# One block for the last layer's routing and low-rank adapters

## The edit

`route` and `lora` become one block, `adapters`. TensorE issues the logits, the low-rank products and the base products of six batches in one row before it waits for the gate weights; base and adapter products of seven batches have accumulators of their own. GpSimd multiplies the bias by the gate once and adds it to x; VectorE's separate bias add is gone. The transposed low-rank values are copied by ScalarE. SyncE stores each batch when its x is done. (The bias, which was added to the product and then multiplied by the gate, is multiplied first.) The code of `route` is removed.

```diff
-def route(nc, core, tag, kind, A, xT, gates, before_it, y=None):
...
-def lora(nc, core, tag, A, x, gate, xn, xnT, gates, before):
...
+def adapters(nc, core, tag, A, x, gate, xT, y_out, before_it):
     ps, ident = core["ps"], core["ident"]
...
+    E, R, TOP = 8, 4, 2
     ER = E * R
+    LOGITS, LOW = 0, 7
     with ExitStack() as c:
         sb = lambda n, s: c.enter_context(nc.sbuf_tensor(f"{tag}_{n}", s, FP32))
         sem = lambda n: core["phases"].sem(f"{tag}_{n}")
+        wr, before = sb("wr", [P, KD, E]), sb("before", [TQ, E, E])
         wl, left, right, bias = sb("wl", [P, KD, D]), sb("left", [P, KD, ER]), sb("right", [ER, D]), sb("bias", [TQ, D])
...
+        core["phases"].ask(tag, [(wr[:], A["wr"].rearrange("(k p) n -> p k n", p=P)), (before[:], A["before"].partition_broadcast(TQ)),
+                                 (wl[:], A["wl"].rearrange("(k p) n -> p k n", p=P)), (left[:], A["left"].rearrange("(k p) n -> p k n", p=P)),
+                                 (right[:], A["right"]), (bias[:], A["bl"].partition_broadcast(TQ))])
+        before_it()
+        logits, top = sb("logits", [TQ, B, E]), sb("top", [TQ, B])
+        greater, equal, rank = sb("greater", [TQ, B, E, E]), sb("equal", [TQ, B, E, E]), sb("rank", [TQ, B, E])
+        shifted, exps, picked = sb("shifted", [TQ, B, E]), sb("exps", [TQ, B, E]), sb("picked", [TQ, B, E])
+        total, inv, weight = sb("total", [TQ, B]), sb("inv", [TQ, B]), sb("weight", [TQ, B, E])
+        low, lowT, bias_gated = sb("low", [TQ, B, ER]), sb("lowT", [ER, N]), sb("bias_gated", [TQ, D])
+        logits_ready, low_ready, steps, exp_asked, exp_ready = sem("logits_ready"), sem("low_ready"), sem("steps"), sem("exp_asked"), sem("exp_ready")
+        weight_ready, low_scaled, lowT_ready, lowT_copied = sem("weight_ready"), sem("low_scaled"), sem("lowT_ready"), sem("lowT_copied")
+        out_ready, bias_ready, biased, x_done, stored = sem("out_ready"), sem("bias_ready"), sem("biased"), sem("x_done"), sem("stored")
         block = core["phases"].block(c)
+
+        @block.sync
+        def _(sp):
+            for b in range(B):
+                sp.wait_ge(x_done, b + 1)
+                sp.dma_start(y_out[b], x[:, b, :]).then_inc(stored, 16)
+            sp.wait_ge(stored, 16 * B)
+
+        @block.gpsimd
+        def _(pool):
+            nc.gpsimd.tensor_scalar(bias_gated[:], bias[:], gate, None, ALU.mult).then_inc(bias_ready, 1)
+            pool.wait_ge(bias_ready, 1)
+            for b in range(B):
+                nc.gpsimd.tensor_tensor(x[:, b, :], x[:, b, :], bias_gated[:], ALU.add).then_inc(biased, 1)
         @block.tensor
         def _(pe):
             for b in range(B):
                 for k in range(KD):
...
+                    last = nc.tensor.matmul(ps[0:TQ, LOGITS, b * E:(b + 1) * E], xT[:, k, b * TQ:(b + 1) * TQ], wr[:, k, :], start=k == 0, stop=k == KD - 1)
+            last.then_inc(logits_ready, 1)
+            for b in range(B):
+                for k in range(KD):
+                    last = nc.tensor.matmul(ps[0:TQ, LOW, b * ER:(b + 1) * ER], xT[:, k, b * TQ:(b + 1) * TQ], left[:, k, :], start=k == 0, stop=k == KD - 1)
             last.then_inc(low_ready, 1)
+            def base(b):
+                for k in range(KD):
+                    nc.tensor.matmul(ps[0:TQ, 1 + b % 7, 0:D], xT[:, k, b * TQ:(b + 1) * TQ], wl[:, k, :], start=k == 0, stop=False)
+
+            def turn(half):
+                for b in range(4):
+                    last = nc.tensor.transpose(ps[0:ER, LOGITS, b * TQ:(b + 1) * TQ], low[:, 4 * half + b, :], ident[0:TQ, 0:TQ])
+                last.then_inc(lowT_ready, 1)
+
+            def adapted(b):
+                nc.tensor.matmul(ps[0:TQ, 1 + b % 7, 0:D], lowT[:, b * TQ:(b + 1) * TQ], right[:], start=False, stop=True).then_inc(out_ready, 1)
+
+            for b in range(B - 2):
+                base(b)
             pe.wait_ge(low_scaled, 1)
...
+            turn(0)
+            base(B - 2)
+            pe.wait_ge(lowT_copied, 1)
+            turn(1)
+            for b in range(4):
+                adapted(b)
             pe.wait_ge(lowT_copied, 2)
...
+            for b in range(4, B):
+                if b == B - 1:
+                    pe.wait_ge(x_done, 1)
+                    base(b)
+                adapted(b)
+
+        @block.scalar
+        def _(act):
+            act.wait_ge(exp_asked, 1)
+            nc.scalar.activation(exps[:], shifted[:], ACT.Exp).then_inc(exp_ready, 1)
+            for i in range(2):
+                act.wait_ge(lowT_ready, i + 1)
+                nc.scalar.activation(lowT[:, i * HALF:(i + 1) * HALF], ps[0:ER, LOGITS, 0:HALF], ACT.Copy).then_inc(lowT_copied, 1)
         @block.vector
         def _(dve):
+            chain = Chain(dve, steps)
             v = nc.vector
+            dve.wait_ge(logits_ready, 1)
+            chain.step(v.tensor_copy(logits[:], ps[0:TQ, LOGITS, 0:B * E].rearrange("p (b e) -> p b e", e=E)))
+            chain.step(v.tensor_reduce(top[:], logits[:], AX.X, ALU.max))
+            v.tensor_tensor(shifted[:], logits[:], bcast(top[:], 2, E), ALU.subtract).then_inc(exp_asked, 1)
+            ranks(nc, chain, logits[:], before[:], E, greater[:], equal[:], rank[:])
+            chain.step(v.tensor_scalar(picked[:], rank[:], TOP - 0.5, None, ALU.is_lt))
+            dve.wait_ge(exp_ready, 1)
+            chain.step(v.tensor_reduce(total[:], exps[:], AX.X, ALU.add))
+            chain.step(v.reciprocal(inv[:], total[:]))
+            chain.step(v.tensor_tensor(picked[:], exps[:], picked[:], ALU.mult))
+            v.tensor_tensor(weight[:], picked[:], bcast(inv[:], 2, E), ALU.mult).then_inc(weight_ready, 1)
             dve.wait_ge(low_ready, 1)
...
+            dve.wait_ge(weight_ready, 1)
+            v.tensor_tensor(low[:].rearrange("p b (e r) -> p b e r", r=R), ps[0:TQ, LOW, 0:B * ER].rearrange("p (b e r) -> p b e r", e=E, r=R),
+                            bcast(weight[:], 3, R), ALU.mult).then_inc(low_scaled, 1)
             for b in range(B):
                 dve.wait_ge(out_ready, b + 1)
...
                 dve.wait_ge(biased, b + 1)
...
+                v.scalar_tensor_tensor(x[:, b, :], ps[0:TQ, 1 + b % 7, 0:D], gate, x[:, b, :], ALU.mult, ALU.add)\
+                    .then_inc(x_done, 1)
...
             normal = lambda: layernorm_all(nc, core, "l7a", x, xn, xT=xnT, settle=True)
-            routing = lambda: route(nc, core, "r3", "top2", {**const, **sub("L3_ffn_", dict(wr="gate_w"))}, xnT, gates, normal)
-            lora(nc, core, "f3", sub("L3_ffn_", dict(wl="W_lin", bl="b_lin", left="left", right="right")), x, gate(7), xn, xnT, gates, routing)
-        if add is not None:
-            layernorm_all(nc, core, "partial", x, xn, add=add)
-        with ExitStack() as c2:
-            stored = core["phases"].sem("stored")
-            block = core["phases"].block(c2)
-
-            @block.sync
-            def _(sp):
-                sp.dma_start(y_out.rearrange("b t d -> t b d"), x[:]).then_inc(stored, 16)
-                sp.wait_ge(stored, 16)
+            adapters(nc, core, "f3", {**const, **sub("L3_ffn_", dict(wr="gate_w", wl="W_lin", bl="b_lin", left="left", right="right"))},
+                     x, gate(7), xnT, y_out, normal)
```

More of the change, by code:

```diff
@@ L2261, in sparse_experts @@
         core["phases"].run_ahead(block, False)
-def lora(nc, core, tag, A, x, gate, xn, xnT, gates, before):
+def adapters(nc, core, tag, A, x, gate, xT, y_out, before_it):
     ps, ident = core["ps"], core["ident"]
-    E, R = 8, 4
+    E, R, TOP = 8, 4, 2
     ER = E * R
+    LOGITS, LOW = 0, 7
     with ExitStack() as c:
@@ L2272, in lora @@
         sem = lambda n: core["phases"].sem(f"{tag}_{n}")
+        wr, before = sb("wr", [P, KD, E]), sb("before", [TQ, E, E])
         wl, left, right, bias = sb("wl", [P, KD, D]), sb("left", [P, KD, ER]), sb("right", [ER, D]), sb("bias", [TQ, D])
-        low, lowT, part = sb("low", [TQ, B, ER]), sb("lowT", [ER, N]), sb("part", [TQ, 2, D])
-        core["phases"].ask(tag, [(wl[:], A["wl"].rearrange("(k p) n -> p k n", p=P)), (left[:], A["left"].rearrange("(k p) n -> p k n", p=P)),
-                           (right[:], A["right"]), (bias[:], A["bl"].partition_broadcast(TQ))])
@@ L2277, in lora @@
-        before()
-        low_ready, low_scaled, lowT_ready, lowT_copied = sem("low_ready"), sem("low_scaled"), sem("lowT_ready"), sem("lowT_copied")
-        out_ready, biased, x_done = sem("out_ready"), sem("biased"), sem("x_done")
-        block = core["phases"].block(c)
+        core["phases"].ask(tag, [(wr[:], A["wr"].rearrange("(k p) n -> p k n", p=P)), (before[:], A["before"].partition_broadcast(TQ)),
+                                 (wl[:], A["wl"].rearrange("(k p) n -> p k n", p=P)), (left[:], A["left"].rearrange("(k p) n -> p k n", p=P)),
+                                 (right[:], A["right"]), (bias[:], A["bl"].partition_broadcast(TQ))])
@@ L2285, in _ @@
                 for k in range(KD):
```

(32 more changed lines are left out.)

## The program it belongs to

```python
def _L3_ffn_ref(hidden_states, W_lin, b_lin, gate_w, left, right):
    # hidden_states: layer-normed x; left (8, 256, 4), right (8, 4, 256), TOP_K = 2
    x = hidden_states.reshape(-1, d_in)
    scores = jax.nn.softmax(x @ gate_w.T, axis=-1)
    weights, idx = jax.lax.top_k(scores, TOP_K)
    base = x @ W_lin.T + b_lin
    t = jnp.einsum('nd,nkdr->nkr', x, left[idx])
    out_k = jnp.einsum('nkr,nkro->nko', t, right[idx])
    lora = jnp.sum(weights[..., None] * out_k, axis=1)
    return (base + lora).reshape(bsz, seq, -1)
...
x = x + jnp.tanh(g_ffn[3]) * _L3_ffn_ref(_layernorm(x, axis=-1), ...)
```

## Where the time went without the edit

| | before |
|---|---|
| median of 3 runs | 1948.24 us (1941.53 to 1948.53) |
| profiled execution | 1941.35 us, span 1939.5 us |
| TensorE busy | 1587.9 us, 82% of the span |
| VectorE / ScalarE / GpSimd busy | 52% / 38% / 25% |
| last block of attention ends (VectorE) | 1876.4 us |
| `route`'s first matmul starts | 1886.27 us |
| `lora`'s last matmul ends | 1932.7 us |
| VectorE's last update of x ends | 1933.65 us |
| base product of one batch, four matmuls 128x256, granted clock 0.50 | 1.98 us |
| adapter product of one batch, two matmuls of 32 rows, same clock | 1.12 us |
| the same kind of four 128x256 matmuls in the attention (L856), clock near full | 1.12 us |
| GpSimd: bias added to a batch of x (L813); gate times bias (L810) | 0.725 us; 0.92 us |
| VectorE: bias add on a batch (L2316); update of x (L2318) | 0.42 us; 0.48 us |

### One profiled run, no edit

The page is one execution under the profiler, slowest core; times in us unless marked ns, Lnnn a source line. Parts: engine busy times, 40 slices in busy tenths (PEclk is TensorE's granted clock), DMA queues, the critical chain, the costliest instruction groups (busy, mean ns, idle before and its releaser), DMA issues. The chain is left out here.

```text
span 1939.5 us, 32051 instructions
## 1 busy us (share of the span) xinstructions
PE 1587.9 (82%) x11558; PEld 1133.6 (58%) x11558; DVE 1015.8 (52%) x2006; ACT 744.1 (38%) x1778; POOL 487.9 (25%) x502
## 2 busy tenths in 40 slices
PE   0999999998486782999789999948876991799977
PEld 0455555555354461676689999935654771566654
DVE  3555565554556325666675554446763225455552
ACT  1245344444155131666443333326651220354440
POOL 0432333231010201201067635652102002432210
PEclk9999999999798695999799999969995996999985
DMA  3900000000050112000255422233316002000000
GB/s 125 311 22 9 9 7 2 1 1 1 23 181 10 47 49 64 18 25 10 78 169 166 140 89 65 62 100 99 104 42 214 28 22 73 25 17 17 10 11 19
DMA packets 70190, 119.58 MB, mean 62 GB/s; under 512 B 11284, under 2 KB 55892, under 8 KB 68568
## 3 DMA queue, kind: packets, MB, share of 16 engines
q1 hardware_dynamic: 57944, 90.10, 14.7%
q0 software_dynamic: 6048, 21.93, 3.5%
q10 hardware_dynamic: 6048, 5.51, 0.8%
HBM read 101.92 MB, written 30.54 MB: 68 GB/s over the span
## 5 line engine op out<-in xcount | busy, mean ns | idle before, releaser
L1040 DVE TENSOR_REDUCE a_nmax<-ps 112x2 f32<-112x750 f32 x192 | 171.2, 933 | 114.2 <-PE ps L874 71.8
L961 ACT ACTIVATE a_probs<-ps,a_nmax 112x375 f32<-112x375 f32 x384 | 188.8, 590 | 12.1 <-DVE a_nmax L1040 12.1
L891 PEld LDWEIGHTS ps<-ident,a_probs 112*125 112x125 f32 x1152 | 145.7, 191 | 65.9 <-issue 45.4
L891 PE MATMUL ps<-ident,a_probs 112*125 112x112 f32 x1152 | 173.3, 287 | 1.1 <-ACT a_probs L961 1.1
L223 PE MATMUL ps<-ident,xn 112*128 112x112 f32 x144 | 29.2, 398 | 162.1 <-DVE xn L183 150.6
L968 ACT ACTIVATE a_probsT<-ps 125x336 f32<-125x336 f32 x192 | 76.3, 448 | 138.3 <-PE ps L891 138.3
L223 PEld LDWEIGHTS ps<-ident,xn 112*128 112x128 f32 x144 | 26.1, 227 | 165.9 <-DVE xn L183 153.9
L1674 PE MATMUL ps<-e_up_high,e_x_high 128*128 (+2 forms) x336 | 111.8, 333 | 3.9 <-DVE e_h L1916 3.9
L874 PE MATMUL ps<-a_kT,a_qm 32*112 32x375 f32 x768 | 89.2, 534 | 28.4 <-ACT a_probs L961 23.6
L1675 PE MATMUL ps<-e_up_low,e_x_high 128*128 (+2 forms) x336 | 108.2, 322 | 0.0
L1676 PE MATMUL ps<-e_up_high,e_x_low 128*128 (+2 forms) x336 | 108.1, 322 | 0.0
(11 more groups left out here) (436 smaller groups left out, 3550.7 us busy)
## 6 DMA issues: line engine op xcount, KB each, us to landing
e_w<-in_L_ffn_W SPq DMA_DIRECT2D x16, 1024.0 KB, 9.4
e_w<-in_L_ffn_w SPq DMA_DIRECT2D x16, 512.0 KB, 8.1
e_x_tile<-sorted_x SPq DMA_DIRECT2D x32, 256.0 KB, 2.8
e_up_raw<-in_L_ffn_W POOLq DMA_DIRECT2D x5, 1364.0 KB, 6.5
a_cT<-in_ctxT SPq DMA_DIRECT2D x16, 375.0 KB, 3.0
sorted_x<-in_zeros SPq DMA_DIRECT2D x1, 5504.0 KB, 33.2
sorted_y<-in_zeros SPq DMA_DIRECT2D x1, 5504.0 KB, 49.4
e_up_raw<-in_L_ffn_W SPq DMA_DIRECT2D x4, 1364.0 KB, 6.7
```

Of the source, the lines that this page charges most:

```text
L891: last = nc.tensor.transpose(ps[0:KT, TURN[at % 2], t * TQ:(t + 1) * TQ], probs[:, at % 8, t * KT:(t + 1) * KT], ident[0:TQ, 0:TQ])
L961: nc.scalar.activation(probs[:, (4 * i + j) % 8, :], ps[0:TQ, j, 0:CK], ACT.Exp, bias=nmax[:, i % 8, j:j + 1]).then_inc(exped, 1)
L1040: nc.vector.tensor_reduce(nmax[:, i % 8, 2 * pair:2 * pair + 2], ps[0:TQ, 2 * pair:2 * pair + 2, 0:CK], AX.X, ALU.max, negate=True).then_i ...
```

## Timing with the edit

Run time went down by 1.2%.

The changed kernel takes 1924.54 us (median of 4 runs, 1915.15 to 1927.64) against 1948.12 us of the kernel before (median of 4, 1941.53 to 1948.53). The ratio is 0.9879, with a 95% interval of 0.9838 to 0.9919: 23.6 us faster. The profiled execution took 1923.18 us, its span is 1921.4 us.

A forecast was written before the change was run, and what follows sets the result against it. TensorE's products, with waits for VectorE, then one store bound the last 53 us; waits, bias and store give 10.3 us (1938 us), the clock another 6.7 us, together 17 us, to 1931 us; range 1924 to 1942 us.

The forecast's parts named there:

- three standstills of TensorE gone: Kernel end: waits for ranking 5.84 us, scaled low-rank values 0.52 us and their copy 1.24 us vanish, 7.6 us.
- products at a higher clock: Kernel end: clock rises near the end of the base-product row, saving 6.7 us of later TensorE work; chance 60%.
- bias add and store at the end: After the last product: last bias add of 0.42 us leaves the path, batchwise stores save about 2.3 us.
- the time of the rise: Row of six base products: clock expected to rise near the end of its 11.9 us of 128-row products.
- the ratio: TensorE work after the rise: 1.12 to 1.98 us for one base product, saving 43% of 15 us.
- the attention stage that served as the example of a rise: Attention stage: clock went from 0.50 to 0.95 by 780 us after some 14 us of 128-row products with gaps.
- The store: Kernel end: seven of eight new stores hide behind products, saving about 2.3 us, block boundary included.
- The bias: Kernel end: GpSimd's adds take the last 0.42 us bias add off the path; the other seven were already hidden.

## Afterwards

### Why the kernel became faster, and where the forecast missed

**The main cause is TensorE's clock.** It gave 12 to 16 us of the 27 us that the end of the kernel lost; the standstills of TensorE gave 7.6 us and the batchwise store 3 us. In the kernel before, every batch had a base product of 128 rows and then an adapter product of 32 rows, and the granted clock stayed at 0.50 (1.2 GHz) through 25 us of them. The change puts six base products in one row, and the clock goes to 1.00 (2.4 GHz) in it. With the old order put back in the new block, the ranking still hidden, the kernel is only 8 us faster than before (ratio 0.9959) and not 23.6 us (0.9879), and the clock stays at 0.50 although TensorE is busy 24.83 of 25 us. With the order of the change, but the wait of TensorE for the gate weights (6.1 us) put back, the clock rises and the kernel is 18.5 us faster (0.9905). That the 32 rows are what holds it down is shown by widening the adapter product to 128 rows: in the kernel before, with nothing else changed, the clock rose, the stretch from the first logits product to the end of the kernel went from 53.2 to 42.4 us, and the whole kernel became 16 us faster (0.9917); in the new block with the old order the stretch went from 43.5 to 31.9 us. The widening gives 128 rows to the weight load as well as to the product; which of the two matters was not told apart.

The Trainium skill, "TensorE: Matmul & The Clock Gate", Part 1, gates the clock by how busy the array has been and lets a sustained busy stretch bring it to 2.4 GHz. The six base products agree with that; the 25 us at 99% busy and 0.50 do not, and there the measurement decides: time in which the profile shows TensorE busy was not enough.

**Where the time went**, between the two profiles, in the stretch from the first logits product to the end of the kernel: 53.2 us before, 25.9 us after, 27.3 us less. These are differences of the two profiles' rows.

| part | forecast | measured |
|---|---|---|
| three standstills of TensorE gone | 7.6 us | 7.6 us |
| products at a higher clock | 6.7 us | 15.7 us (38.8 us of products took 23.1 us) |
| bias add and store at the end | 2.7 us | 4.0 us |

**The standstills: right.** The forecast was that the ranking (5.84 us), the scaling (0.52 us) and the copy (1.24 us) would all hide behind queued products, and the chain of work that ends the changed kernel shows products back to back, without a wait.

**The clock: right in kind, too small.** The forecast was that the clock rises within the row of six base products, with a chance of 60%, and it came in all four kernels profiled with this order: the changed one, and those with the standstill, the single store and the bias on VectorE put back. The size, 6.7 us, was wrong in two terms. First the time of the rise: I put it near the end of the 11.9 us of base products, and it came 4 us after their start in the changed kernel's profile and 5 to 6 us after it in the three others. So the row itself took 7.1 us in the changed kernel's profile, a gain of 4.8 us for which the forecast had nothing. Second the ratio: I took 1.12 to 1.98 us, 0.57, from four matmuls at each clock. The 1.12 us belong to four matmuls that stand by themselves, 1.98 us to four in a row, so the two were not alike. In a row at the high clock a base product took 0.87 us and a 32-row adapter product 0.46 us (3.20 us for seven), 1.33 us together, against 3.10 us at the low clock: 0.43. The 14.7 us of work behind the row took 6.5 us, a gain of 8.2 us. (43% of 15 us is 6.5 us, not the 6.7 us of the sum. And the attention stage that served as the example of a rise, 14 us of 128-row products, had 1.6 us of 32-row products just ahead of it.) One part of the 15.7 us can't be put down to the change: the logits took 3.53 us in the changed kernel's profile and 6.1 us in all others, 2.6 us less, for the clock happened to be up there. Without this, the clock term is 13.1 us in that profile; with the one store put back and with the bias put back the products took 26.6 and 26.3 us, which gives 12.2 and 12.5 us.

**The store: undersized.** I expected 2.3 us, with the end of a block in it, from a load of one batch's size (3.0 us against 5.0 us). With one store of 896 KB put back, what follows the last product was 5.8 us instead of 2.8 us, so the batchwise store is worth 3.0 us, and the block boundary ahead of the old store was another 0.5 us. Eight stores did not run one after another, each with its full time: the last of them landed 2.3 us after the last update.

**The bias: the term held, its reason failed.** I wrote that seven of eight bias adds were hidden anyway and that only the last, 0.42 us, leaves the path. As a difference from the kernel before that holds (0.42 us of its 6.8 us behind the last product). But the seven were hidden at the low clock alone, where a batch's products took 3.10 us and VectorE's two operations 0.90 us. At the high clock seven adapter products come within 3.3 us, and VectorE would have set the pace: with its bias add put back, the stretch from the first adapter product to the last update grew from 5.5 to 7.6 us. The move to GpSimd is worth 2.1 us because the clock rose. It slows the ranking beside it (1.10 us for an operation of 0.69 us), which the queued products hide. The Trainium skill, "GPSIMD Engine Reference", section 8, says that GpSimd shares its interfaces to SBUF with VectorE, which contend where VectorE's instruction has two inputs in SBUF. The trace agrees: with GpSimd idle this two-input operation took 0.69 us again, and a reduction with one input took 0.22 us with GpSimd busy or idle.

**The whole.** The forecast was 1931 us within 1924 to 1942 us, and the kernel took 1924.5 us, at the lower edge. The interval of the ratio reaches from 1917 to 1932 us, so that it fell inside the range was partly luck. The missing 6 us are the clock term above all: 6.7 us forecast, 12 to 13 us measured in three profiles, the luck of the logits left out.

### What to carry to other kernels

When a stretch runs at half clock though TensorE is busy, look at how many rows its matmuls use: one narrow product in three held 2.4 GHz back here for 25 us, and grouping the full products was worth some 15 us (the stretch took 43.5 us without it and 25.9 us with it, of which 2.6 us are the logits' luck); filling the narrow one up to 128 rows by repeating its data was worth 11 us. Price a clock change by the pace in a row of instructions, not by the time of a group that stands alone, and then ask which engine behind TensorE can't keep up with the new pace. In a kernel whose clock transitions vary, compare the stretch that changed by itself, and the whole by several runs.

### What the runs showed that I had not expected

- The clock also falls while TensorE is busy. In the run with the standstill put back it dropped from 1.00 to 0.50 around 1921 us, some 3 us into a row of 32-row adapter products, and the last base product took 2.05 us instead of 1.12 us. In the changed kernel's profile it dropped near 1898.3 us, 2.9 us into the logits, with TensorE busy without a break.
- Another kind of stretch stayed at half clock under full load. In the run with the bias on VectorE the logits and low-rank products, 128 rows deep with results 8 and 32 columns wide, kept TensorE busy without a break for 11.9 us at 0.50, and the clock rose 5 us into the base products behind them. No run here changes these products, so why they stayed at 0.50 is open.
- The same instructions of the last attention took 252.1 us in two profiles (before, and before with 128 rows) and 258.8 to 260.7 us in the other six. In the window below the clock was already 1.00 in the profile before and still 0.50 in the one after, where it rose near 1680 us. First the row of before, then the row of after:

```profile
1661.00:1667.00 6.00, 4.28 (x12) 1.74 (x10) 0.87 (x2) 1.86 (x2) 3.91 (x5) 1.00 0.00 0
```

```profile
1661.00:1667.00 6.00, 4.58 (x7) 1.77 (x7) 0.61 (x1) 0.57 (x1) 3.47 (x5) 0.50 0.00 0
```

  No edit touches that stage, and what decides it stays open. It is 7 to 9 us, a third of the whole effect, and would account for most of the 12 us over which runs of one kernel spread (1915.15 to 1927.64 us); that the unprofiled runs differ by it is not shown.
- Each clock reading rests on one profile per kernel, eight in all; that the order decides is supported by the ratios of the four experiment kernels that were also timed in several runs, but how often the rise is missed was not measured.
